# GpSimd's subtractions in two halves, layer norm scales on GpSimd, router sums kept in PSUM

### Which function is being tuned?

```python
def reference(x, ctx, Wq, bq, Wk, bk, router_w, w1, b1, w2, b2):   # x (4,512,512), ctx (4,512,256)
    # attention: the context makes queries and keys, the values are LN(x)
    q, k = ctx @ Wq.T + bq, ctx @ Wk.T + bk                        # (4,512,128)
    att = softmax(q @ k.T)                                         # (4,512,512)
    x = x + einsum('bln,bmn->blm', layernorm(x), att)
    # top-2 of 8 experts, 128 rows each, all with the same weights
    h = layernorm(x).reshape(2048, 512)
    probs = softmax(h @ router_w.T); top_p, top_i = top_k(probs, 2)
    ...                                                            # place in the expert, dropped over 128
    y = gelu(rows @ w1.T + b1) @ w2.T + b2                         # 512 -> 2048 -> 512
    out = x; out[token] += where(kept, y, 0) * top_p
```

### Which lines change?

Three things are changed. (1) GpSimd's subtractions (context, x, weights ahead) become two instructions of half the size each. (2) What VectorE did around the power -1/2 (add epsilon before it, minus mean times scale after it) is done by GpSimd, in a chain of four instructions. (3) The sums over groups of the router's second product are reduced inside their PSUM bank and read from there, where they went to SBUF; and in the first three batches `x1` of tile 3 stands ahead of `choice` (the two top experts) on VectorE.

```diff
+            def difference(out, a, hi, done):
+                n = a.shape[1] // 2
+                pool.tensor_tensor(out[:, 0:n], a[:, 0:n], hi[:, 0:n], ALU.subtract)
+                pool.tensor_tensor(out[:, n:], a[:, n:], hi[:, n:], ALU.subtract).then_inc(done, 1)
 def lo_ctx(b):
     pool.wait_ge(ctx_hi_ok, b + CC)
-    pool.tensor_tensor(ctx_lo[:, :, :], ctx_src(b), f32(ctx_hi[:, :, :]), ALU.subtract).then_inc(ctx_split, 1)
+    difference(ctx_lo[:, :, :], ctx_src(b), f32(ctx_hi[:, :, :]), ctx_split)
...
-            def power(out_ap, in_ap, done):
-                pool.tensor_tensor(out_ap, in_ap, half_neg[:, 0:in_ap.shape[1]], ALU.pow).then_inc(done, 1)
+            def scales(stats, rs_ap, nm_ap, done):
+                pchain(pool.tensor_scalar(nm_ap, stats[:, :, 1], EPS, None, ALU.add))
+                pchain(pool.tensor_tensor(rs_ap, nm_ap, half_neg[:, 0:nm_ap.shape[1]], ALU.pow))
+                pchain(pool.tensor_tensor(nm_ap, stats[:, :, 0], rs_ap, ALU.mult))
+                pool.tensor_scalar(nm_ap, nm_ap, -1.0, None, ALU.mult).then_inc(done, 1)
...
                 pool.wait_ge(var_ok, nb + 1)
-                power(rstd[:, LT * nb:LT * nb + LT], var_eps[:, :], rstd_ok)
+                if nb >= 1:
+                    pool.wait_ge(xadj_ok, LT * nb)
+                scales(mv, rstd[:, LT * nb:LT * nb + LT], nmr[:, :], nmr_ok)
                 lo_xT(nb, LT - 1)
...
             def variance_x(b, ins):
                 chain(ins)
+                if b >= 1:
+                    dve.wait_ge(nmr_ok, b)
                 for t in range(LT):
                     ins = dve.bn_aggr(mv[:, t, :], bn[:, t, :])
-                chain(ins)
-                dve.tensor_scalar(var_eps[:, :], mv[:, :, 1], EPS, None, ALU.add).then_inc(var_ok, 1)
-            def mean_x(b):
-                dve.wait_ge(rstd_ok, b + 1)
-                if b >= 1:
-                    dve.wait_ge(xadj_ok, LT * b)
-                dve.scalar_tensor_tensor(out=nmr[:, :], in0=mv[:, :, 0], scalar=-1.0, in1=rstd[:, LT * b:LT * b + LT],
-                                         op0=ALU.mult, op1=ALU.mult).then_inc(nmr_ok, 1)
+                ins.then_inc(var_ok, 1)
...
             def take_l(b):
                 dve.wait_ge(g4_done, b + 1)
-                dve.tensor_reduce(lg2[:, b % 2], by_group(L_ps, 2 * E), AX.X, ALU.add).then_inc(g4_ok, 1)
+                chain(dve.tensor_reduce(lg_ps, by_group(L_ps, 2 * E), AX.X, ALU.add))
             def logits_max(b):
                 tiles = slice(LT * b, LT * b + LT)
+                dve.wait_ge(nmr_ok, b + 1)
+                chain(dve.tensor_tensor(lgt[:, :, :], lg_ps[:, :, 0:E],
+                                        rstd[:, tiles].unsqueeze(2).to_broadcast([P, LT, E]), ALU.mult))
+                dve.tensor_tensor(raw[:, tiles, :], lgt[:, :, :], lg_ps[:, :, E:2 * E], ALU.add).then_inc(g4_ok, 1)
                 dve.wait_ge(g4_ok, b + 1)
-                chain(dve.tensor_tensor(lgt[:, :, :], lg2[:, b % 2, :, 0:E],
-                                        rstd[:, tiles].unsqueeze(2).to_broadcast([P, LT, E]), ALU.mult))
-                chain(dve.tensor_tensor(raw[:, tiles, :], lgt[:, :, :], lg2[:, b % 2, :, E:2 * E], ALU.add))
...
                 softmax_norm(nb, 0)
                 softmax_norm(nb, 1)
-                if nb == 1:
-                    mean_x(0)
-                elif b >= 0:
+                if b >= 1:
                     x1(b, 0)
...
                     x1(b, 2)
                     take_g(nb)
                     take_l(b)
-                    logits(b)
+                    logits_max(b)
                     x1(b, 3)
+                    choice(b)
                 if b == 0:
                     stats_rows([0])
-                if b == 1:
-                    mean_rows([0])
                 if nb >= 1 and not last:
                     split_qk(nb + 1, 0)
-                if nb:
-                    mean_x(nb)
```

More of the change, by code:

```diff
@@ L125, in build @@
         mv = sb("mv", [P, LT, 2])
-        var_eps = sb("var_eps", [P, LT])
         rstd = sb("rstd", [P, NT])
@@ L132, in build @@
         grw = sb("grw", [P, HC, GW])
-        lg2 = sb("lg2", [P, 2, LT, 2 * E])
         lgt = sb("lgt", [P, LT, E])
@@ L161, in build @@
         mvf = sb("mvf", [P, RT, 2])
-        vef = sb("vef", [P, RT])
         rsf = sb("rsf", [P, RT])
@@ L198, in build @@
         G_ps, L_ps = Pb[0], Pb[1]
+        lg_ps = L_ps[:, :].rearrange("p (t g) -> p t g", t=LT)[:, :, 2 * E:4 * E]
         pos_ps = Pb[0][:, 0:2 * E * NT]
@@ L225, in build @@
         attT_done, attT_hi_ok, attT_lo_ok = sem("attT_done"), sem("attT_hi_ok"), sem("attT_lo_ok")
-        var_ok, rstd_ok, nmr_ok, xadj_ok = sem("var_ok"), sem("rstd_ok"), sem("nmr_ok"), sem("xadj_ok")
+        var_ok, nmr_ok, xadj_ok, pool_chain = sem("var_ok"), sem("nmr_ok"), sem("xadj_ok"), sem("pool_chain")
         xm_done, x1_done = sem("xm_done"), sem("x1_done")
@@ L236, in build @@
         xg_in = [sem(f"xg_in{r}") for r in range(RT)]
-        varf_ok, rsf_ok, xn_ok, xgT_done, xgT_hi_ok, xgT_lo_ok = (sem("varf_ok"), sem("rsf_ok"), sem("xn_ok"), sem("xgT_done"),
+        varf_ok, xn_ok, xgT_done, xgT_hi_ok, xgT_lo_ok = (sem("varf_ok"), sem("xn_ok"), sem("xgT_done"),
                                                                  sem("xgT_hi_ok"), sem("xgT_lo_ok"))
@@ L334, in lo_xT @@
                 cols = slice(t * P, (t + 1) * P)
-                pool.tensor_tensor(xT_lo[:, :, cols], xT_raw[:, :, cols], f32(xT_hi[:, :, cols]),
-                                   ALU.subtract).then_inc(xT_split, 1)
-            def power(out_ap, in_ap, done):
-                pool.tensor_tensor(out_ap, in_ap, half_neg[:, 0:in_ap.shape[1]], ALU.pow).then_inc(done, 1)
+                difference(xT_lo[:, :, cols], xT_raw[:, :, cols], f32(xT_hi[:, :, cols]), xT_split)
+            pchain = Chain(pool, pool_chain)
+            def scales(stats, rs_ap, nm_ap, done):
[3 more added lines that the diff above has]
+                pool.tensor_scalar(nm_ap, nm_ap, -1.0, None, ALU.mult).then_inc(done, 1)
             for ap, step_, mult, base in ((iota_row, 1, 0, -FAR), (iota_tile, 1, 0, 0), (iota_chunk, P, 0, -FAR), (row1, 0, 1, 1)):
@@ L346, in early_w1 @@
                 pool.wait_ge(ahead_w1_hi, s + 1)
-                pool.tensor_tensor(w1_lo[:, w1_slot(s)], w1_raw[:, :, s * P:(s + 1) * P], f32(w1_hi[:, w1_slot(s)]),
-                                   ALU.subtract).then_inc(early_w1_ok, 1)
+                difference(w1_lo[:, w1_slot(s)], w1_raw[:, :, s * P:(s + 1) * P], f32(w1_hi[:, w1_slot(s)]), early_w1_ok)
             def early_w2(s):
                 pool.wait_ge(ahead_w2_hi, s + 1)
-                pool.tensor_tensor(w2_lo[:, w2_slot(s)], w2_raw[:, s, :], f32(w2_hi[:, w2_slot(s)]),
-                                   ALU.subtract).then_inc(early_w2_ok, 1)
+                difference(w2_lo[:, w2_slot(s)], w2_raw[:, s, :], f32(w2_hi[:, w2_slot(s)]), early_w2_ok)
             for b in range(-1, B - 1):
@@ L369, in _ @@
                     pool.wait_ge(varf_ok, 1)
-                    power(rsf[:, 0:1], vef[:, 0:1], rsf_ok)
+                    scales(mvf[:, 0:1], rsf[:, 0:1], nmf[:, 0:1], nmf_ok)
             def gather(r):
@@ L382, in _ @@
                 pool.wait_ge(varf_ok, r + 1)
-                power(rsf[:, r:r + 1], vef[:, r:r + 1], rsf_ok)
+                scales(mvf[:, r:r + 1], rsf[:, r:r + 1], nmf[:, r:r + 1], nmf_ok)
             for r in range(TB, RT):
@@ L387, in _ @@
                 pool.wait_ge(varf_ok, rows_step(r) + 1)
-                power(rsf[:, r:r + 2], vef[:, r:r + 2], rsf_ok)
+                scales(mvf[:, r:r + 2], rsf[:, r:r + 2], nmf[:, r:r + 2], nmf_ok)
             pool.wait_ge(table_out, 16)
@@ L754, in stats_rows @@
                     ins = dve.bn_aggr(mvf[:, r, :], bnf[:, r, :])
[L755 to L762, removed]
+                ins.then_inc(varf_ok, 1)
             split_qk(0, 0)
@@ L925, in logits_of_ranks @@
                 dve.wait_ge(rtab_in, 16 * RT)
+                dve.wait_ge(nmf_ok, rows_step(RT - 1) + 1)
                 dve.tensor_tensor(pr[:, :, :], rtab[:, :, 0:E], rsf[:, :].unsqueeze(2).to_broadcast([P, RT, E]),
@@ L988, in _ @@
             stats_rows([2])
-            mean_rows([1])
             stats_rows([3])
-            mean_rows([2])
             early_g(2)
-            mean_rows([3])
             lo_w1(0, 0, 0)
@@ L1013, in _ @@
                         stats_rows([r, r + 1])
-                    if not end and f == 1:
-                        mean_rows([r, r + 1])
                     if not end and f == 2:
                         stats_rows([r + 2, r + 3])
-                    if not end and f == 3:
-                        mean_rows([r + 2, r + 3])
                     if not end and f in (2, 4):
```

### Where does the old version spend its time?

One profiled execution on the slowest core, in us unless ns is written; L12 is line 12 of the kernel. 1 busy time (PEld: TensorE's weight loads), 2 busy tenths in 40 slices (PEclk: granted clock), 3 DMA queues, 4 the chain that ended last, 5 costly groups with the idle time before them and its releaser, 6 DMA issues.

```text
span 290.4 us, 3997 instructions
## 1 busy us (share of the span) xinstructions
PE 276.2 (95%) x1340; PEld 219.9 (76%) x1340; DVE 197.5 (68%) x451; ACT 139.3 (48%) x252; POOL 71.3 (25%) x78
## 2 busy tenths in 40 slices
PE   8899897999999998999999999999999999999992
PEld 3666666678677777899988888888888888888871
DVE  3689999899899989787574553476754443443441
ACT  4664944936948078637843732432332332332300
POOL 3433293294361045312720000004100000000022
PEclk9999999999999999999999999999999999999999
DMA  6991865963791322400000000001200000000002
GB/s 206 380 373 58 301 242 196 347 254 112 257 349 55 135 87 61 144 1 20 8 4 0 2 0 0 0 0 72 74 1 0 0 0 0 0 0 0 2 34 111
DMA packets 14592, 28.23 MB, mean 97 GB/s; under 512 B 1320, under 2 KB 2088, under 8 KB 14576
## 3 DMA queue, kind: packets, MB, share of 16 engines
q1 hardware_dynamic: 13120, 24.02, 23.2%
q0 software_dynamic: 1456, 4.00, 4.5%
HBM read 21.59 MB, written 6.43 MB: 96 GB/s over the span
## 4 chain that ended last, share of the span: by engine, by line
PE 80%; DVE 12%; ACT 4%; issue 2%; POOL 0%; POOLq 0%; ACTq 0%
PE E L1058 12%; PE E L1059 12%; PE E L1060 12%; PE X L1058 8%; PE X L1059 7%; PE X L1060 7%; PE P L1059 5%; PE P L1060 5%; PE P L1058 5%; PE P L1128 2%; DVE bn L684 1%; PE P L1084 1%; DVE xrow L706 1%; DVE nmax L674 1%; DVE attT_lo L715 1%
## 5 line engine op out<-in xcount | busy, mean ns | idle before, releaser
L533 ACT ACTIVATE att<-E,b1c 128x512 f32<-128x512 f32 (+1 forms) x32 | 21.1, 660 | 53.3 <-PE E L1060 53.3
L469 ACT ACTIVATE w_hi<-w_raw 128x512 fp32r<-128x512 f32 (+1 forms) x40 | 25.1, 630 | 35.5 <-PE P L1060 35.1
L396 POOL DMA_INDIRECT out<-xrow,id_put x8 | 8.5, 1067 | 131.7 <-DVE xrow L955 130.3
L909 DVE TENSOR_TENSOR w_lo<-w_raw,w_hi 128x512 fp32r<-128x512 f32 x32 | 22.1, 690 | 14.1 <-ACT w_hi L469 14.1
L904 DVE TENSOR_TENSOR w_lo<-w_raw,w_hi 128x512 fp32r<-128x512 f32 x32 | 22.0, 687 | 6.7 <-ACT w_hi L466 6.1
L1058 PE MATMUL E<-xT_hi,w_hi 128*128 128x512 f32 x64 | 24.9, 389 | 0.0
L1059 PE MATMUL E<-xT_lo,w_hi 128*128 128x512 f32 x64 | 24.9, 389 | 0.0
L1060 PE MATMUL E<-xT_hi,w_lo 128*128 128x512 f32 x64 | 24.9, 389 | 0.0
L466 ACT ACTIVATE w_hi<-w_raw 128x512 fp32r<-128x512 f32 (+1 forms) x40 | 24.7, 622 | 0.0
L335 POOL TENSOR_TENSOR xT_lo<-xT_raw,xT_hi 128x512 fp32r<-128x512 f32 x16 | 20.4, 1291 | 14.2 <-ACT xT_hi L420 14.1
L1058 PE MATMUL E<-attT_hi,w_hi 128*128 128x384 f32 (+1 forms) x64 | 23.5, 366 | 0.0
(11 more groups left out here) (272 smaller groups left out, 712.2 us busy)
## 6 DMA issues: line engine op xcount, KB each, us to landing
xT_raw<-in_xT SPq DMA_DIRECT2D x4, 1024.0 KB, 7.1
xrow<-in_x SPq DMA_DIRECT2D x4, 1024.0 KB, 9.3
w_raw<-in_w1T SPq DMA_DIRECT2D x4, 1024.0 KB, 9.8
w_raw<-in_w2T SPq DMA_DIRECT2D x4, 1024.0 KB, 11.7
out<-xrow SPq DMA_DIRECT2D x16, 256.0 KB, 3.4
ctx_raw<-in_ctxT SPq DMA_DIRECT2D x2, 512.0 KB, 8.0
ctx_raw<-in_ctxT SPq DMA_DIRECT2D x2, 256.0 KB, 3.4
hot<-in_ctxT SPq DMA_DIRECT2D x1, 512.0 KB, 4.7
```

Of the source, the lines that this page charges most:

```text
L396: pool.indirect_dma_start(out_rows[:, :], bass.IndirectOffsetOnAxis(ap=id_put[:, r:r + 1], axis=0), xg[:, r, :], None, bounds_check=N - 1, ...
L469: act.activation(w2_hi[:, slot], w2_raw[:, bass.ds(f, 1), :].rearrange("p a h -> p (a h)"), ACT.Copy).then_inc(done, 1)
L533: act.activation(g[:, slot, cols], h_ps[slot][:, cols], ACT.Gelu, bias=b1c[:, bass.ds(f, 1)]).then_inc(gelu_ok, 1)
L909: dve.tensor_tensor(w2_lo[:, slot], w2_raw[:, bass.ds(f, 1), :].rearrange("p a h -> p (a h)"), f32(w2_hi[:, slot]), ALU.subtract).then_inc ...
```

### What were the times without the change?

| | |
|---|---|
| time, median of 3 runs | 292.76 us (292.67 to 292.87) |
| profiled execution: time / its span | 292.13 us / 290.4 us |
| TensorE matmul busy | 276.2 us, 95% of the span |
| VectorE busy | 197.5 us, 68% |
| ScalarE busy | 139.3 us, 48% |
| GpSimd busy | 71.3 us, 25% |
| chain that ended last | TensorE 80%, VectorE 12%, ScalarE 4% |
| granted TensorE clock | 1.00 in every stretch |

### Did it help?

Change in run time: -1.0%.

The kernel after takes 289.64 us (289.57 to 289.71, 4 runs) against 292.74 us (292.67 to 292.87) for the kernel before: 3.10 us less, a ratio of 0.9895 with a 95% interval of 0.9879 to 0.9910.

The account below looks back on a forecast made before the run. TensorE was taken to set the time nearly everywhere, held up by VectorE in batch 1; 292.76 us less 3.13 us of waits gave 289.6, plus 0.1 us kept for costs: 289.7 us, range 288.9 to 291.2.

Parts of the forecast that it names:

- The sum of three waits, 3.13 us: Batch 1: TensorE's waits for softmax (0.74 us), residual row of tile 3 (1.36) and k_lo (1.03) should all go.
- An instruction that reads only SBUF, small or fast, stands: VectorE in batch 1: such an instruction is held until GpSimd's current subtraction, 1.26 us each, is over.
- Over 3 us of VectorE before k_lo against 1.36 and 1.03 us: Batch 1: VectorE saves over 3 us ahead of k_lo, against TensorE's waits of 1.36 and 1.03 us.
- What still stands waits for half as long: VectorE in batch 1: instructions still held by GpSimd's subtractions wait half as long; no separate time given.
- Scales one or two tenths later; I keep 0.1 us: GpSimd: halves cost a second start, scales come one or two tenths later, x of batch 1 loads later; 0.1 us kept.
- The way to the other side: GpSimd, busy 35 to 44 us, gets longer, opening new TensorE waits over 3.1 us: about 293.6 us; chance of slower 0.03.

### Why was the prediction right?

The forecast was 289.7 us (288.9 to 291.2); measured were 289.64 us.

**The main cause.** TensorE waited for VectorE in the stage of batch 1 (from its energies to those of batch 2), and VectorE was late there because GpSimd's subtractions held its instructions. A sum of 32 elements took 1.21 us with both operands in SBUF beside a subtraction, and 0.19 us with one of them in PSUM beside a subtraction of the same size, in a kernel in which only the place of the router's sums was changed. With only GpSimd's subtractions halved it took 0.67 us. With all of the change in, the stage is 3.65 us shorter. Timeline of GpSimd in the kernel before, the subtractions beside VectorE's instructions of 1.17 us (27.54 to 28.71) and 1.43 us (35.74 to 37.17).

```profile
27.39 1.28 POOL L335 TENSOR_TENSOR xT_lo<-xT_raw,xT_hi 128x512 fp32r<-128x512 f32 x1
...
34.74 2.41 POOL L330 TENSOR_TENSOR ctx_lo<-ctx_raw,ctx_hi 128x1024 fp32r<-128x1024 f32 x1 [6.06 <-ACT ctx_hi L413]
```

They end at 28.67 and 37.15 us, 0.04 and 0.02 us before the held ones. The Trainium skill, SBUF — State Buffer, Who interferes with whom, states that a VectorE instruction with two SBUF inputs contends with a GpSimd instruction that reads SBUF, since its second input comes through a read interface that both share, and that `tensor_scalar` can contend as well; the same page's Summary: rules for kernel authors has the second one to issue "fully blocks" until the first finishes. These traces agree: single held instructions of VectorE ended within 0.1 us of the end of a GpSimd instruction, the pair of the choice and the long scalar operations within 0.3 us, and those with an operand in PSUM weren't held.

**The sum of three waits, 3.13 us.** The forecast took TensorE's three idle times in that stage (0.74, 1.36 and 1.03 us) as the gain. Right in kind, a little small in size: all three are gone and the stage won 3.65 us. An idle time in the timeline begins at the modelled end of the last matmul, which here lies 0.07 to 0.18 us behind the moment at which the next could have started. By matched starts the same three waits were worth 0.81, 1.52 and 1.21 us, and 0.11 us went with small differences between them.

**"An instruction that reads only SBUF, small or fast, stands".** This was the forecast's rule for what a subtraction of GpSimd holds. Too wide. Timeline of VectorE, then of GpSimd, in the kernel after.

```profile
53.77 2.46 DVE L694 BATCH_NORM_STATS2 bn<-xrow 128x6 f32<-128x512 f32 x4
```

```profile
53.22 1.29 POOL L330 TENSOR_TENSOR ctx_lo<-ctx_raw,ctx_hi 128x512 fp32r<-128x512 f32 x1 [4.00 <-ACT ctx_hi L423]
```

In the kernel after, four statistics instructions with one SBUF input each took 2.46 us at 53.77 us, beside subtractions, and 2.46 us at 32.30 us, most of it beside none. Held were instructions with two SBUF operands and scalar operations with one, from SBUF to SBUF (the 1.43 us above; and 1.09 us for one of 0.49 us, in the kernel after with its subtractions whole again).

**"Over 3 us of VectorE before k_lo against 1.36 and 1.03 us".** The forecast added up what VectorE would save ahead of `k_lo` and found more than TensorE waited. Right: VectorE ended up waiting 0.46 us for ScalarE ahead of `k_lo`. But the parts don't add. Alone, moving the batches' scales took the kernel from 292.73 to 290.33 us, logits in PSUM to 291.24, halves to 292.08 and the order to 292.25 (the last two within the noise of no gain): 5.0 us together, where the whole gave 3.1. In the stage of batch 1 they won 1.46, 1.37, 1.33 and 0.66 us, 4.82 together, where the whole won 3.65. The holds stand one behind another, and what is won ahead brought VectorE sooner to the next one: the choice of experts, held for 1.61 us before, took 2.71 with the scales moved alone and 2.35 with the logits in PSUM alone.

**"What still stands waits for half as long".** True of the holds, which fell from 1.21 to 0.67 us with halves alone, but worth little. Alone the halves won 1.33 us of the stage and 0.65 us of the time, within the noise, because VectorE then stood 1.86 us for a power at the end of GpSimd's longer queue; with the subtractions made whole again in the kernel after, the stage was only 0.10 us longer. With whole subtractions that kernel took 289.87 us, so the scales' move, the PSUM operands and the order made nearly all of the gain; no run has just two of these three.

**"Scales one or two tenths later; I keep 0.1 us".** The forecast kept 0.1 us for GpSimd's second starts and the later scales. This term was mis-sized and in the wrong place. The batches' scales opened no wait of TensorE, but the chain of four instructions took 1.5 to 1.8 us a gathered row, and that gave back 0.38 us in the stage of the gathered rows. With epsilon and means of those rows on VectorE again TensorE waited 0.55 and 0.63 us instead of 0.73 and 1.17, and the kernel took 289.29 us. That this error and the one on the size of the waits have opposite signs is a part of why 289.7 came so near, and the medians show 0.25 us less than the intervals do; so a hit to 0.06 us is partly luck.

**The way to the other side.** The forecast feared that a longer GpSimd would open new waits of TensorE. GpSimd did get longer: from the start of the context's subtraction to the end of the work on batch 1's scales it took 11.57 us (34.26 to 45.83), before 9.60 (34.74 to 44.34). But TensorE has no idle time from 24 to 70 us. VectorE no longer needs the result of GpSimd's power ahead of `k_lo`, for which it stood 1.86 us with the halves alone.

### What carries over to other kernels?

Look for small VectorE instructions that last longer than the same ones elsewhere in the trace, and lay their ends beside those of GpSimd's instructions; if they meet, give two-operand ones an operand in PSUM or take them out of the stretch, before making GpSimd's instructions smaller. Measure such repairs together: each moved VectorE on to the next hold or to a wait in another queue here. Move small work to GpSimd only where nobody waits for its end: four dependent instructions on it took 1.5 to 1.8 us here.

### What did the runs show of the hardware?

- A wait of 2.00 us, after which the clock stood at 0.50 for more than three microseconds, cost 1.40 us in the kernel with the order alone. Waits of 1.36 and 1.03 us with 2 us of work between them, in the profiled execution of the kernel before, left it at 1.00, and so did single waits of 1.88 us (halves alone) and 2.10 us (the kernel after with its subtractions whole). What decides between them no run here shows. The Trainium skill, TensorE: Matmul & The Clock Gate, What's actually happening, has only two levels, 1.2 and 2.4 GHz; this trace agrees, with 0.50 and 1.00. Four of ten runs of the kernel with the order alone had a mean clock of 0.991 to 0.993 and took 293.1 to 293.8 us against 292.73 us before, so the repair of one of two waits, if it joins the two into one, can make a kernel slower in part of its executions.
- GpSimd needs about 0.1 us for a second start: a pair of halves starts every 1.39 us, a whole subtraction every 1.26 us. Its power of four elements took 1.04 us, its addition or product of four 0.20 to 0.25 us, and 0.52 us for the addition that started just behind a scalar operation of VectorE from SBUF to SBUF.
